# Signal rows as the stationary operand, factors spread through DRAM

## The diff under test

The signal becomes the stationary operand of the first product, and the mask the moving one with 193 columns, so the result has the signal's rows on partitions. The scaled signals of two tiles (48 rows) are turned by TensorE, copied by VectorE, stored to DRAM and read back spread over 128 partitions; this is done once in two tiles. The mix factor is now a scalar per partition in VectorE's multiplication, and GpSimd's mixing goes away. At a channel's end TensorE turns the sum back. The squares of a later tile are transposed between the chunks of the product.

```diff
+            def spread_z(it, p):                                   # SyncE
+                q = it * (N // 2) + p
+                eng.wait_ge(z_copied, q + 1)
+                wait(eng, prod_ready, past(2 * q - 2))
+                for j in range(2):
+                    eng.dma_start(z_d[p % 2, j].rearrange("r (b i) t -> (r b) i t", i=N),
+                                  zrow[(3 * j + 1) * B:(3 * j + 3) * B, :].unsqueeze(1).to_broadcast([2 * B, N, HALF])
+                                  ).then_inc(z_stored, 16)
+                eng.wait_ge(z_stored, past(32 * (q + 1)))
+                for rows in HALVES:
+                    eng.dma_start(zspread[rows, p % 2, :, :, :],
+                                  z_d[p % 2].rearrange("j r q t -> q j r t")).then_inc(z_loaded[p % 2], 16)
...
             def refill(l, n, it):
                 for j in range(N):
+                    if j in (2, 4, 6):
+                        spread_z(it - 1, j // 2)
...
-            def mixed_signal(t, j, par):                           # GpSimd
...
-                a = acc[:, par, :, :, :]
-                eng.tensor_tensor(a, a, prod[:, :, :, :], ALU.add).then_inc(acc_done, 1)
+                a = acc[:, par, :, :]
+                eng.tensor_tensor(a, a, prod[:, :, :], ALU.add).then_inc(acc_done, 1)
...
-            def finish_sum(f, it, par):
+            def finish_sum(f):
-                eng.wait_ge(acc_done, past(it * ADDS))
                 eng.wait_ge(u_ready, f + 1)
-                eng.tensor_tensor(a, a, prod[:, :, :, :], ALU.add).then_inc(u_added, 1)
-                eng.wait_ge(u_added, past(f + 1))
-                eng.wait_ge(y_psum, past(f))
-                eng.tensor_tensor(Yt[:, :, :], a[:, :, 0, :], a[:, :, 1, :], ALU.add).then_inc(Yt_ready, 1)
+                eng.tensor_tensor(Yt[:, :, :], Yt[:, :, :], tail[:, :, 1, :], ALU.add).then_inc(Yt_ready, 1)
...
-            def products_sm(t, j, par):                            # TensorE
-                eng.wait_ge(En_ready, t + 1)
-                eng.wait_ge(prod_ready, past(t))
-                for k, n in ((0, P), (1, REST)):
-                    for m in range(SCH):
-                        for ri in range(2):
-                            last = eng.matmul(SMT[0:n, k, :], En[:, j % 2, ri, m, k * P:k * P + n],
-                                              sigs[par][:, m, (1 - ri) * BI:(3 - ri) * BI], ...)
+            def products_sm(t, j, par, chunks):
+                if 0 in chunks:
+                    eng.wait_ge(En_ready, t + 1)
+                    eng.wait_ge(prod_ready, past(t))
+                for m in chunks:
+                    for ri in range(2):
+                        last = eng.matmul(SM, sigs[par][:, m, (1 - ri) * BI:(3 - ri) * BI], En[:, j % 2, ri, m, :], ...)
+            def turn_z(t, j):
+                eng.wait_ge(szT_ready, t + 2)
+                turn(Z0, szT[:, 0, j:j + 2, :].rearrange("p j q -> p (j q)"))
+                turn(Z1, szT[0:REST, 1, j:j + 2, :].rearrange("p j q -> p (j q)")).then_inc(z_psum, 1)
...
                     scratch(t, j, it, f, par, fetch)
-                    products_sm(t, j, par)
+                    products_sm(t, j, par, (0, 1))
                 if j + 4 >= 0:
                     transpose_squares(t + 4, j + 4)
+                if it is not None:
+                    products_sm(t, j, par, (2,))
+                    if j % 2 == 1 and not (last and j == N - 1):
+                        turn_z(t + 1, (j + 1) % N)
                 if j + 1 >= 0:
                     if it is not None:
                         scratch_free(j, f, fetch)
+                        if j % 2 == 1 and not (last and j == N - 1):
+                            eng.wait_ge(z_copied, it * (N // 2) + (j + 1) // 2 + 1)
                     transpose_raw(t + 1, j + 1, 1).then_inc(im_ready, 1)
...
             def finish_smears(it, par):
...
+                eng.wait_ge(acc_done, past(it * ADDS))
+                for k, n in ((0, P), (1, REST)):
+                    for v, to in enumerate((ident, con("turned", ALLP))):
+                        last = eng.matmul(IS[0:n, (2 + k) * P:(3 + k) * P], acc[:, par, v, k * P:k * P + n], to, ...)
...
+            def copy_z(q):                                         # VectorE
+                eng.wait_ge(z_psum, q + 1)
+                eng.wait_ge(z_stored, past(32 * q))
+                eng.tensor_copy(zrow[:, 0:P], Z0)
+                eng.tensor_copy(zrow[:, P:HALF], Z1).then_inc(z_copied, 1)
...
-                eng.tensor_tensor(to..., windows(szm[:, :, :])..., m.unsqueeze(3).to_broadcast([P, 2, 2, 2, BI]), ALU.mult)
+                eng.scalar_tensor_tensor(to, SM.unsqueeze(1).to_broadcast([P, 2, HALF]), mixcol[:, c, j:j + 1],
+                                         zspread[:, p % 2, j % 2, :, :], ALU.mult, ALU.mult).then_inc(prod_ready, 1)
...
             def step(...):
                 t = base + j
-                if j + 1 >= 0:
-                    inverse_sums(t + 1, j + 1)
+                if j + 2 >= 0:
+                    inverse_sums(t + 2, j + 2)
                 if j + 3 >= 0:
                     magnitudes(t + 3, j + 3)
...
+                    if j % 2 == 1 and not (last and j == N - 1):
+                        copy_z(it * (N // 2) + (j + 1) // 2)
                 if j + 1 >= 0:
                     mask_natural(t + 1, j + 1, ...)
```

More of the change, by code:

```diff
@@ L61 @@
 _at = 0
-for _name, _n in (("ident", P), ("samebatch", P), ("rows2", P), ("groupmean", P),
-                  ("batchof", P), ("nodeof0", P), ("nodeof1", P), ("onehot", N), ("same", P)):
+for _name, _n in (("ident", P), ("samebatch", P), ("rows2", P),
+                  ("batchof", P), ("nodeof0", P), ("nodeof1", P), ("onehot", N), ("same", P), ("turned", P)):
     COLS[_name] = (_at, _n)
@@ L88, in constants @@
         put(f"nodeof{h}", (batchof & (i[:, None] == h * TMJ + jg[None, :])) * 1.0)
+    put("turned", (np.arange(P)[:, None] % BI == np.arange(P)[None, :] % BI) * (ri[None, :] - ri[:, None]) * 1.0)
     put("onehot", (i[:, None] == np.arange(N)[None, :]) * 1.0)
@@ L126, in smear_layers @@
         Et = sb("Et", P, 4, 2, SCH, HALF)
[L127 to L132, removed]
+        szT = sb("szT", P, SCH, N, 3 * B)
+        zrow = sb("zrow", 2 * 3 * B, HALF)
+        zspread = sb("zspread", P, 2, 2, 2, HALF)
+        prod = sb("prod", P, 2, HALF)
+        acc = sb("acc", P, 2, 2, HALF)
+        shared = sb("shared", P, 4 * P)
+        tail = shared[:, :].rearrange("p (k w q) -> p k w q", k=2, w=2)
+        xT = shared[:, 0:SCH * P].rearrange("p (k q) -> p k q", q=P)
+        tmall = sb("tmall", P, TMH, 2 * TMP)
         mixB = sb("mixB", P, TMH, P)
@@ L174, in smear_layers @@
         IS = ps("IS", P, 2 * 512)
-        SMT = IS[:, 768:1024].rearrange("p (k q) -> p k q", q=P)
+        SM = IS[:, 1024 - HALF:1024]
+        Z0 = IS[0:2 * 3 * B, 1024 - HALF - P:1024 - HALF]
+        Z1 = WR[0:2 * 3 * B, 3 * 512 - REST:3 * 512]
         def slots(bank, at, stride, count, size):
@@ L179, in slots @@
             return bass.AP(a.tensor, a.offset, [a.ap[0], (stride, count), (1, size)])
-        WN0, RE0, TM0 = 0, 831, HALF
+        WN0, RE0, TM0 = 0, 1024 - HALF, HALF
         WN = slots(WR, WN0, WIDE, SCH, HALF)
-        RE = slots(WR, RE0, SLOT, SCH, HALF)
+        RE = slots(WR, RE0, HALF, SCH, HALF)
         IM = slots(IS, 0, SLOT, SCH, HALF)
@@ L210, in smear_layers @@
         szT_ready = sem("szT_ready")
-        szm_ready = sem("szm_ready")
+        z_psum = sem("z_psum")
+        z_copied = sem("z_copied")
+        z_stored = sem("z_stored")
+        z_loaded = [sem(f"z_loaded{k}") for k in range(2)]
         wr_ready = sem("wr_ready")
@@ L222, in smear_layers @@
         u_ready = sem("u_ready")
-        u_added = sem("u_added")
+        u_made = sem("u_made")
         params_read = sem("params_read")
@@ L241, in smear_layers @@
         nb_copied = sem("nb_copied")
[L242 to L245, removed]
         xn_ready = sem("xn_ready")
@@ L257, in smear_layers @@
         x_kept = sem("x_kept")
-        pool_gate = sem("pool_gate")
+        pe_gate = sem("pe_gate")
         load_gate = sem("load_gate")
@@ L357, in _ @@
                     refill(l, 0, l * C)
[L358 to L361, removed]
+                spread_z(l * C, 0)
                 with eng.Fori(0, C // 2) as pair:
                     it = l * C + pair * 2
-                    load_mix(pair * 2 + 1, 1, it + 1)
                     refill(l, pair * 2 + 1, it + 1)
-                    load_mix(pair * 2 + 2, 0, it + 2)
+                    spread_z(it + 1, 0)
                     refill(l, pair * 2 + 2, it + 2)
-            for j in range(AHEAD):
-                eng.wait_ge(Et_ready, past(TILES - N + j + 1))
-                load(0, 0, j)
+                    spread_z(it + 2, 0)
+            for j in range(N):
+                if j in (2, 4, 6):
+                    spread_z(LAYERS * C - 1, j // 2)
+                if j < AHEAD:
```

(126 more changed lines are left out.)

39 lines of the change are left out of this document (12 added, 27 removed).

## What the kernel has to compute

```python
sig  = jnp.fft.fft(x, n=S, axis=-1)              # x normalised by group, (b, i, c, s)
mask = isoftmax(knowledge_mask, axis=-2)         # softmax of |mask| along s, phase kept
corr = ...                                       # by the channel means
sm   = einsum('bics,jcst->bijct', sig, mask)     # the first product
colA = sig[:, None] * sm                         # times the signal of node j
tm   = einsum('bjct,jcst->bjcs', sig, mask)      # the second product
colB = sig[:, :, None] * tm[:, None]
entangled = cos(pol) * irfft(colA) + sin(pol) * irfft(colB)
mix  = exp(-0.5 * ((corr - mean_i) / std_i) ** 2)
y    = sum over j of (mix * entangled + (1 - mix) * x) / N
x    = x + y
```

## The kernel as it stood

| | before |
|---|---|
| median of 3 runs | 2883.07 us (2882.53 to 2885.9) |
| profiled execution | 2880.53 us, span 2878.7 us |
| TensorE busy | 2596.6 us (90%) |
| GpSimd busy | 2510.3 us (87%) |
| ScalarE busy | 2295.7 us (80%) |
| VectorE busy | 2225.8 us (77%) |
| granted TensorE clock, mean | 0.972 |
| chain that ended last | TensorE 48%, VectorE 19%, issue 12%, GpSimd 10%, ScalarE 9% |

### Profiler output for the unedited kernel

How to read it: one execution, slowest core, us unless ns; L and a number is a source line. 1 busy time by engine, 2 the same in 40 slices (tenths; PEclk the granted TensorE clock), 3 DMA queues, 4 the chain that set the end, 5 groups by cost and what they waited for, 6 DMA issues and landing times.

```text
span 2878.7 us, 79108 instructions
## 1 busy us (share of the span) xinstructions
PE 2596.6 (90%) x28232; PEld 2431.1 (84%) x28232; DVE 2225.8 (77%) x5216; ACT 2295.7 (80%) x3472; POOL 2510.3 (87%) x2223
## 2 busy tenths in 40 slices
PE   3999999999799999999979999999997999999997
PEld 3888898889689888898868898889886889898896
DVE  5778787787687887878858777787876877878776
ACT  5888888888488888888858888888885888888886
POOL 2999899899499999899959898899995988999997
PEclk8999999999899999999989999999998999999999
DMA  5544444444244444444424444444443444444443
GB/s 182 177 153 163 159 162 164 153 159 160 95 162 157 153 170 157 169 150 156 166 92 153 163 164 161 161 153 161 162 150 108 153 158 162 159 154 165 157 167 101
DMA packets 152268, 444.11 MB, mean 154 GB/s; under 512 B 6964, under 2 KB 8372, under 8 KB 151732
## 3 DMA queue, kind: packets, MB, share of 16 engines
q1 hardware_dynamic: 151860, 438.62, 44.5%
HBM read 437.42 MB, written 1.17 MB: 152 GB/s over the span
## 4 chain that ended last, share of the span: by engine, by line
PE 48%; DVE 19%; issue 12%; POOL 10%; ACT 9%; DVEq 1%; DMA 1%; POOLq 0%; SPq 0%; ACTq 0%
PE IS L646 19%; PE QT L605 6%; PE WR L605 6%; PE WR L662 6%; DVE expT L858 4%; PE IS L723 4%; PE IS L605 4%; ACT wT L403 3%; DVE scr L929 2%; POOL qsum L493 2%; POOL wT L499 2%; ACT expT L411 2%; DVE prod L892 2%; PE IS L742 2%; ACT squares L396 2%
## 5 line engine op out<-in xcount | busy, mean ns | idle before, releaser
L396 ACT ACTIVATE squares<-raw 128x2304 f32<-128x2304 f32 x358 | 756.9, 2114 | 124.2 <-POOL qsum L493 124.2
L493 POOL TENSOR_TENSOR qsum<-squares 128x1152 f32<-128x1152 f32 x357 | 751.9, 2106 | 31.5 <-ACT squares L396 31.5
L411 ACT ACTIVATE expT<-expT,negk 128x384 f32<-128x384 f32 x1065 | 643.0, 607 | 107.6 <-DVE negk L861 104.8
L499 POOL TENSOR_TENSOR wT<-wT,expT 128x768 f32<-128x768 f32 x355 | 649.8, 1830 | 10.2 <-ACT expT L411 10.0
L646 PE MATMUL IS<-sig_even,En 128*128 128x128 f32 (+1 forms) x4608 | 581.6, 285 | 44.9 <-issue 33.2
L858 DVE CUSTOM_DVE_ANT_0 expT<-QT,wT 128x384 f32<-128x384 f32 x1065 | 535.5, 552 | 90.2 <-ACT wT L405 69.4
L646 PEld LDWEIGHTS IS<-sig_even,En 128*128 128x128 f32 (+1 forms) x4608 | 540.6, 172 | 75.5 <-issue 70.9
L403 ACT ACTIVATE wT<-QT,tiny 128x1152 f32<-128x1152 f32 x356 | 432.6, 1215 | 201.8 <-PE QT L605 201.5
L877 DVE TENSOR_TENSOR Et<-IS,wT 128x579 f32<-128x579 f32 x353 | 267.2, 757 | 331.1 <-PE IS L605 328.8
L646 PE MATMUL IS<-sig_odd,En 128*65 128x128 f32 (+1 forms) x3840 | 457.1, 276 | 12.0 <-DVE prod L892 12.0
L605 PE MATMUL QT<-cst,qsum 128*128 128x128 f32 x3204 | 422.1, 276 | 48.8 <-DVE kmax L858 38.5
(11 more groups left out here) (131 smaller groups left out, 3403.4 us busy)
## 6 DMA issues: line engine op xcount, KB each, us to landing
raw<-L_knowledge_mask SPq DMA_DIRECT2D x358, 1152.0 KB, 5.3
mixX<-mix_rows SPq DMA_DIRECT2D x44, 256.0 KB, 3.3
dft<-dft_table SPq DMA_DIRECT2D x1, 1152.0 KB, 16.4
idft<-idft_table SPq DMA_DIRECT2D x1, 768.0 KB, 17.4
xall<-x SPq DMA_DIRECT2D x1, 576.0 KB
out<-xall SPq DMA_DIRECT2D x1, 576.0 KB, 4.8
cst<-consts_table SPq DMA_DIRECT2D x1, 516.0 KB
xall<-x SPq DMA_DIRECT2D x1, 480.0 KB
```

The lines of the kernel that those rows point to most:

```text
L396: eng.activation(squares[:, :, :], raw[:, j % RAW, :, :], ACT.Square).then_inc(squares_ready, 1)
L411: e = eng.activation(a, a, ACT.Exp, bias=negk[:, j % 4, k:k + 1], accum_out=zsum[:, j % 4, k:k + 1])
L493: eng.tensor_tensor(qsum[:, j % 2, :, :], v[:, :, :, 0], v[:, :, :, 1], ALU.add).then_inc(qsum_ready, 1)
L499: eng.tensor_tensor(w[:, 0:2, :], w[:, 0:2, :], e[:, 0:2, :], ALU.mult)
```

## Forecast, written ahead of the run

The prediction took the closed loop between TensorE's product and VectorE's masks and multiplication to bound plain steps. Odd steps +158, even steps -26 and channel ends -57 gave net +75 us: 2,960 us, range 2,830 to 3,060.

## On the chip

Run time went up by 12.3%.

The changed kernel takes 3242.59 us (3227.09 to 3245.93, 4 runs) against 2883.07 us: 1.123 times as long (95% interval 1.120 to 1.126), 360 us more. The forecast was 2,960 us, 2,830 to 3,060. The profiled execution is the fastest one, 3227.09 us.

A forecast was written before the change was run, and what follows sets the result against it.

The forecast's parts named there:

- The product gets 0.7 us shorter, 2.1 us: First product on TensorE: twelve fp32 products become six with 193 columns, 2.81 us to 2.1 us by columns.
- Masks start at 3.75 us of an odd step instead of 1.33: VectorE, odd steps: turned rows come 3.3 us into the step, then some 0.45 us of copies precede the masks.
- The step then ends after masks, multiplication and a hand-over, 7.25 us: Odd step: after 3.75 us, masks 2.86, multiplication 0.5 and 0.15 to the next product give 7.25 us against 6.0.
- +0.9 us for each of 176 odd steps, since scratch work hides some: Odd steps: 1.25 us longer, less where scratch work already made them wait; +158 us in all.
- Even steps 0.15 us shorter: 176 even steps, without copies of turned rows: -0.15 us each, -26 us in all.
- Channel ends 57 us cheaper: GpSimd, channel ends: most of the sum's wait (114.5 us over 44 channels) goes, about 1.3 us a channel.
- The store and reload fit: Turned rows through DRAM: store and reload have about 9 us until needed, and should fit.
- The strongest way to the other side, TensorE and GpSimd, both over 90% busy, set the pace and the copies hide, near 2,760 us: Most steps: 0.5 us off each of 352 tiles, copies hidden in existing waits; chance of faster 0.27.

## Looking back

### Why the prediction was right in direction and wrong in size

The main cause of the 360 us is the place of the turned rows in the order of two engines. In every second step VectorE's queue holds the copies of the turned rows ahead of the four mask operations, and TensorE makes those rows last, behind the product and the transposes of the squares. VectorE stands 469 us in that wait, 2.7 us in each of 176. With the copies on ScalarE, and the second piece of the rows moved beside the first for that, the kernel took 2855.5 us, 387 us less than the changed kernel. With the product in one piece and the turn directly behind it, ahead of the squares, it took 2911.3 us; with the product in one piece and the turn left behind the squares, 3228.2 us. So it is the place of the turn, and not the cut of the product.

- *The product gets 0.7 us shorter, 2.1 us.* Right: in one piece its 12 records take 2.13 to 2.23 us at the full clock.
- *Masks start at 3.75 us of an odd step instead of 1.33.* Right: 3.98 us in the median odd step.
- *The step then ends after masks, multiplication and a hand-over, 7.25 us.* Too short. Two odd steps in which the clock stayed at 1.00 took 7.73 and 7.85 us; there the next product begins 0.2 us behind the multiplication, so the path was about right and its terms were a little small. There is a branch that the sum did not follow: TensorE's transposes of the weights and of the raw mask wait for the third mask operation, since they overwrite the PSUM columns it reads. With the clock at 1.00 it ends together with the other. In an odd step in which the clock fell it is the longer one: the multiplication ends 7.14 us into the step, the next product begins behind the transposes, at 8.06.
- *+0.9 us for each of 176 odd steps, since scratch work hides some.* This is the term that failed: it measured 333.1 us over 172 odd steps, +1.9 us each. With TensorE's gaps filled, and so without most of the falls of the clock, it was +1.5 us, so about 0.4 of it goes with the clock and the rest is the longer step and a discount that hardly came. The second, fourth, sixth and eighth step of a channel grew by 2.4, 2.0, 0.7 and 2.6 us. Only the sixth hid anything: in every second channel it had already taken 8.4 us, and takes 8.1 now.
- *The granted clock.* It had no term in the sum. TensorE waits twice in an odd step, 0.73 us for the copies and 1.16 us for the masks in the same step (132.6 and 246.1 us in all; the second wait was 88.1 us before), and in 95 of 172 odd steps its clock goes from the level of 2.4 GHz to that of 1.2 GHz for a part of the odd step's end and the start of the next. With the two gaps filled by idle transposes the clock went from 0.901 to 0.962 and the time fell by 93 us, with VectorE's wait as long as ever; so about 93 us of the loss was clock. The Trainium skill, "TensorE: Matmul & The Clock Gate", section "HAM oscillation — how this bites in real kernels", describes a kernel that loses the full clock in a wait of every loop turn and pays for it in the work behind; the traces here agree on the price, with 2.89 us instead of 1.47 for the same 8 product records, and not on how often, since here it is about every second odd step.
- *Even steps 0.15 us shorter.* Wrong: +0.07 us each (1365.6 to 1378.6 us over 176). Without the turned rows they were 0.32 us shorter each, so there was a gain. Where it went is open: with the gaps filled, and the clock nearly restored, the even steps still took 1375.2 us.
- *Channel ends 57 us cheaper.* Not seen in the wait it was read from: GpSimd's wait at a channel's end stayed (114.5 to 133.1 us). What that wait costs, now that GpSimd is busy 64% of the time, no run shows.
- *The store and reload fit.* By and large right: without them the kernel took 3176.1 us, in one run, 66 us less. How these 66 us come about is left open. With the copies on ScalarE, where the steps are shorter, the loads do begin to show: VectorE waits 68.9 us for them, against 14.2 in the changed kernel.
- *The strongest way to the other side, TensorE and GpSimd, both over 90% busy, set the pace and the copies hide, near 2,760 us.* Its own terms, 0.5 us in 352 tiles, give 2,707 us, and GpSimd was at 87%. The gain it spoke of is there, and larger: with the turned rows left out whole the kernel took 2665.6 us. The copies did not hide where the change put them; on ScalarE 387 of the 577 us went that lie between the changed kernel and the one without the rows, and the kernel came out 1% faster than before.

Why the order is so tight: the turned rows lie in the PSUM bank of the product and of the last raw block, whose last two columns they share, so TensorE also waits for the copies before it goes on with the raw transposes (132.6 us). The Trainium skill, "PSUM — Partial Sum Buffer", section "PSUM bank collisions raise a hardware error", says that two engines may not be in one bank of the same partitions at once; no run here breaks that rule, so none shows it.

### What to carry to other kernels

A small operation put into an in-order queue costs what it waits for, not what it takes: 0.34 us of copies (1115.18 to 1115.52 in one odd step) held VectorE for 2.7 us on average, since they stood ahead of work that was ready and behind the last thing another engine made. Give such a hand-over to an engine that has slack at that moment, or have the rows made first. Before adding up a step, follow every branch that hangs on the delayed operation, here the transposes that wait to overwrite its input, and give the clock that TensorE may lose in the new gaps a term of its own.

### What the runs showed of the hardware that was not expected

Gaps of 0.73 and 1.16 us, with 0.9 us of transposes between them, stood ahead of a fall of the granted clock to 0.71 in the stretch and 0.51 in the next; it came back while TensorE was busy without a gap. No gap near the 95 falls in odd steps was longer than 1.45 us. But the two gaps do not decide it: of the 82 odd steps that have both, a fall began in 51, and in 31 the clock stayed at 1.00 in that step and the next. What decides is open. Extra matmuls in such gaps made the kernel faster by 93 us.

The stop of TensorE at the end of a loop turn (a wait put down to "issue" ahead of the product) was 33.2 us over 16 before and 47.6 in the changed kernel. It was 43.1 without the store and loads and 34.0 without the turned rows, so the traffic of the store and loads makes up at most a small part of the increase; where the rest comes from is open.
